# A ternary feed-forward whose second weight is rounded one block earlier

### Which function is being tuned?

```python
def weight_quant(w):
    scale = 1.0 / jnp.clip(jnp.mean(jnp.abs(w)), 1e-05)
    return jnp.clip(jnp.round(w * scale), -1.0, 1.0) / scale

def bitlinear158(x, w, b):               # w1: 1024 x 256, w2: 256 x 1024
    xq = act_quant(rms_norm(x))          # rows rounded to 8 bits
    return jnp.einsum('bsd,od->bso', xq, weight_quant(w)) + b

h = jax.nn.silu(bitlinear158(x, w1, b1))
h = jax.nn.gelu(h, approximate=False)
h = layer_norm(h, ln_g, ln_b)
return bitlinear158(h, w2, b2)
...
# the recurrence ahead of it
x = x + _wkv(time_decay, time_first, _layernorm(x), ctx)
x = x + _L0_ffn_ref(_layernorm(x), w1, b1, ln_g, ln_b, w2, b2)
```

### Which lines change?

The three rounding operations of the second weight move from the start of GpSimd's second block into the first block, still behind the scales. ScalarE's copies of the turned second weight and of the shift rows move from ahead of gelu to behind it. At the recurrence's start the queue waits until the two small vectors have landed before it issues the feed-forward's loads.

```diff
--- before.py
+++ after.py
@@ -610,6 +610,7 @@
             def _(sp):
                 sp.dma_start(rate[:, :], time_decay).then_inc(in_, 16)
                 sp.dma_start(first[:, :], time_first).then_inc(in_, 16)
+                sp.wait_ge(in_, 32)
                 ahead(sp)
 
             @block.tensor
@@ -992,6 +993,17 @@
                 for g in range(1, NG):
                     farthest(g)
 
+            @block.gpsimd
+            def _(pool):
+                pool.wait_ge(scaled, 1)
+                nc.gpsimd.tensor_scalar(W2[:, :, :], W2[:, :, :], scale[:, 1:2], ROUND, ALU.mult,
+                                        ALU.add).then_inc(w2_ternary, 1)
+                pool.wait_ge(w2_ternary, 1)
+                nc.gpsimd.tensor_scalar(W2[:, :, :], W2[:, :, :], ROUND, 1.0, ALU.subtract,
+                                        ALU.min).then_inc(w2_ternary, 1)
+                pool.wait_ge(w2_ternary, 2)
+                nc.gpsimd.tensor_scalar(Q2[:, :, :], W2[:, :, :], -1.0, None, ALU.max).then_inc(w2_ternary, 1)
+
         with ExitStack() as banks, nc.Block() as block:
             turn_bank = [banks.enter_context(nc.psum_tensor(f"ffn_turn_bank{k}", [P, H], BF16)) for k in range(2)]
             z_bank = [banks.enter_context(nc.psum_tensor(f"ffn_z_bank{k}", [P, H], F32)) for k in range(2)]
@@ -1113,15 +1125,6 @@
 
             @block.gpsimd
             def _(pool):
-
-                pool.wait_ge(scaled, 1)
-                nc.gpsimd.tensor_scalar(W2[:, :, :], W2[:, :, :], scale[:, 1:2], ROUND, ALU.mult,
-                                        ALU.add).then_inc(w2_ternary, 1)
-                pool.wait_ge(w2_ternary, 1)
-                nc.gpsimd.tensor_scalar(W2[:, :, :], W2[:, :, :], ROUND, 1.0, ALU.subtract,
-                                        ALU.min).then_inc(w2_ternary, 1)
-                pool.wait_ge(w2_ternary, 2)
-                nc.gpsimd.tensor_scalar(Q2[:, :, :], W2[:, :, :], -1.0, None, ALU.max).then_inc(w2_ternary, 1)
                 pool.wait_ge(residual_read, NB)
                 nc.gpsimd.tensor_tensor(X[:, :, :], X[:, :, :], B2[:, :].unsqueeze(1).to_broadcast([P, NB, D]),
                                         ALU.add).then_inc(shifted, 1)
@@ -1201,14 +1204,14 @@
 
                 tiles(act, lagging(keep, silu))
                 silu(NB - 1, 1)
+                act.wait_ge(silu_done, NB)
+                tiles(act, gelu)
                 for o in range(CH):
                     act.wait_ge(w2_turned, o + 1)
                     nc.scalar.activation(W2T[:, :, o * P:(o + 1) * P],
                                          turn_bank[o][:, :].rearrange("p (c o) -> p c o", c=HC),
                                          ACT.Copy).then_inc(w2_kept, 1)
-                act.wait_ge(silu_done, NB)
                 nc.scalar.activation(z_bank[0][:, :], B[:, :], ACT.Copy).then_inc(shift_kept, 1)
-                tiles(act, gelu)
                 act.wait_ge(aggregated, 2 * NB)
                 nc.scalar.activation(root[:, :], hmv[:, :, 1], ACT.Sqrt, bias=eps[:, :]).then_inc(rooted, 1)
 
```

### What does the profiler show before the change?

The page is one execution under the profiler, slowest core; times in us unless marked ns, Lnnn a source line. Parts: engine busy times, 40 slices in busy tenths (PEclk is TensorE's granted clock), DMA queues, the critical chain, the costliest instruction groups (busy, mean ns, idle before and its releaser), DMA issues. The chain is left out here.

```text
span 1768.0 us, 21395 instructions
## 1 busy us (share of the span) xinstructions
PE 1403.2 (79%) x6824; PEld 1057.5 (60%) x6824; DVE 1040.9 (59%) x1522; ACT 741.9 (42%) x1616; POOL 702.1 (40%) x623
## 2 busy tenths in 40 slices
PE   3899999999996453305768888767179999999997
PEld 3788988989885222104323223357157888888886
DVE  5344444444443778787489999779955333333333
ACT  3344444444443664876555545324033332333221
POOL 2322333332210333280166556379734343434332
PEclk8999999999997785858789999889579999999999
DMA  6311122020002000000000000010110101010001
GB/s 185 78 49 30 20 49 48 0 47 0 0 0 69 18 1 0 0 0 6 8 1 1 0 0 0 14 35 1 49 49 1 49 1 49 1 49 0 0 0 48
DMA packets 38216, 42.17 MB, mean 24 GB/s; under 512 B 4880, under 2 KB 34496, under 8 KB 38016
## 3 DMA queue, kind: packets, MB, share of 16 engines
q1 hardware_dynamic: 38144, 41.30, 8.4%
HBM read 39.19 MB, written 2.10 MB: 23 GB/s over the span
## 5 line engine op out<-in xcount | busy, mean ns | idle before, releaser
L2036 POOL TENSOR_TENSOR moe_hidden_rest<-moe_hidden,moe_hidden_head 128x512 fp32r<-128x512 f32 x100 | 129.8, 1298 | 279.2 <-ACT moe_hidden_head L1977 279.2
L360 POOL TENSOR_TENSOR attn_probs<-attn_probs,attn_inverse_sums 128x512 f32<-128x512 f32 x64 | 66.7, 1042 | 352.7 <-DVE attn_inverse_sums L514 352.7
L2150 DVE TENSOR_TENSOR moe_scaled<-moe_silu,moe_value_bank 128x512 f32<-128x512 f32 x88 | 60.6, 688 | 237.5 <-PE moe_value_bank L1876 234.7
L2001 ACT ACTIVATE moe_silu<-moe_gate_bank 128x512 f32<-128x512 f32 x100 | 59.8, 598 | 303.1 <-PE moe_gate_bank L1876 303.1
L1535 POOL TENSOR_TENSOR s_u<-s_dx,s_b_rows 128x1024 f32<-128x1024 f32 x64 | 151.5, 2369 | 88.8 <-ACT s_b_rows L1506 84.8
L1563 DVE TENSOR_TENSOR_SCAN s_h<-s_decay,s_u 128x1024 f32<-128x1024 f32 x64 | 146.1, 2283 | 8.4 <-ACT s_decay L1515 8.3
L1464 PE MATMUL s_y_bank<-s_hc,all_ident 128*128 128x512 f32 x256 | 135.9, 656 | 2.5 <-ACT s_y L1496 1.5
L558 ACT ACTIVATE attn_probs<-attn_s_bank,attn_neg_max 128x128 f32<-128x128 f32 x256 | 90.6, 366 | 66.9 <-DVE attn_neg_max L507 66.9
L531 ACT ACTIVATE attn_probs_turned<-attn_t_bank 128x512 f32<-128x512 f32 x64 | 38.2, 597 | 167.1 <-PE attn_t_bank L398 167.1
L500 DVE TENSOR_SCALAR attn_keys<-attn_k_bank,attn_bk 128x512 f32<-128x512 f32 x64 | 48.0, 751 | 72.9 <-PE attn_k_bank L379 72.9
L1515 ACT ACTIVATE s_decay<-s_delta,s_a 128x508 f32<-128x508 f32 x128 | 82.4, 681 | 6.6 <-DVE s_h L1563 6.6
(11 more groups left out here) (336 smaller groups left out, 4102.2 us busy)
## 6 DMA issues: line engine op xcount, KB each, us to landing
moe_raw<-in_moe_gate SPq DMA_DIRECT2D x5, 640.0 KB, 4.0
moe_raw<-in_moe_value SPq DMA_DIRECT2D x5, 640.0 KB, 5.2
moe_raw<-in_moe_down SPq DMA_DIRECT2D x5, 640.0 KB, 7.0
all_x<-in_x SPq DMA_DIRECT2D x4, 512.0 KB, 5.5
all_y<-in_ctx SPq DMA_DIRECT2D x1, 2048.0 KB, 12.5
attn_codes<-in_L_attn_wq_codes SPq DMA_DIRECT2D x8, 256.0 KB, 2.5
attn_scales<-in_L_attn_wq_scales SPq DMA_DIRECT2D x32, 64.0 KB, 3.2
attn_codes<-in_L_attn_wk_codes SPq DMA_DIRECT2D x8, 256.0 KB, 3.9
```

The lines of the kernel that those rows point to most:

```text
L360: nc.gpsimd.tensor_tensor(PR[:, j, :, :], PR[:, j, :, :], RS[:, j, :].unsqueeze(2).to_broadcast([P, GB, T]), ALU.mult).then_inc(probs_made, 1)
L2036: nc.gpsimd.tensor_tensor(HL[:, r, :], hidden[:, r, :], HH[:, r, :].bitcast(F32), ALU.subtract).then_inc(hl_made, 1)
```

### What were the times without the change?

| what | us |
|---|---|
| time, median of 3 (lowest to highest) | 1769.87 (1767.92 to 1772.11) |
| the profiled execution: its time, its span | 1769.8, 1768.0 |
| mean granted TensorE clock, share of full speed | 0.902 |
| recurrence: start of its block | 563.5 |
| feed-forward: start of the first block | 659.2 |
| ready scales (end of L987) | 664.8 |
| last work of the first block (L933) | 679.9 |
| GpSimd rounds the second weight (L1118, L1121, L1124): starts | 680.27, 682.32, 689.54 |
| the same: durations | 1.98, 7.13, 5.37 |
| neighbour VectorE operation on 16 columns (L1037) | 0.17 |
| gelu of 16 tiles (L1200): start, duration | 736.21, 15.26 |
| statistics of the same tiles on VectorE (L1063): start, duration | 737.29, 19.09 |
| ScalarE idle ahead of the next root (L1213), for VectorE | 4.98 |

### What was predicted before the run?

The prediction took the feed-forward's two blocks as one chain of VectorE and ScalarE work, with TensorE mostly waiting. Its terms, -10.4 + 5.5 - 2.9 = -7.8 us, gave 1762.0 us, range 1757.5 to 1767.0.

### Faster or slower?

New time over old: 0.9936, so faster.

The changed kernel took 1760.25 us (1758.92 to 1761.81) beside 1770.4 us for the kernel before, 10.15 us less by the medians: a ratio of 0.9936, 95% interval 0.9914 to 0.9957, or 7.6 to 15.2 us less. The profiled execution has a span of 1758.4 us instead of 1768.0, with a mean granted TensorE clock of 0.906 instead of 0.902.

A forecast was written before the change was run, and what follows sets the result against it.

The forecast's parts named there:

- chain of small row factors: Second block: without GpSimd's rounding beside them, four VectorE operations fall from 11.17 to about 0.7 us, some 10.4 us gained.
- the neighbour: Second block: an operation of the same shape as the four slow ones, taking 0.17 us.
- Given back in the first block: First block: two negated means fall on the second and third rounding operations, each waiting 2 to 3.5 us, about 5.5 us back.
- Behind gelu: Between silu and gelu: copies and shift rows move to where ScalarE waits 4.98 us for VectorE's statistics, 2.9 us gained.
- The recurrence's loads: Recurrence's start: VectorE reaches the decay rate without idle time, so an earlier arrival of the loads gains nothing.
- The forecast's way to 1773 us: First block: mutual hold-up makes rounding take about 31 us, the block ends some 16.5 us later; no separate chance given.

### Why was the prediction right in its causes, and where its sizes were off?

The main cause of the measured gain is that GpSimd's rounding of the second weight no longer runs beside VectorE's chain of small row factors in the second block. In the three traces that have the rounding there, the chain's last operation ended within 0.03 us of GpSimd's third, and the stretch from the first block's end to the first quantise fell from 15.04 to 4.63 us, 10.41 us, when the rounding was moved. The forecast had 10.4 us for it, four operations of 11.17 us falling to 0.7; they fell to 0.74. One premise of it was weaker than it looked: the neighbour whose 0.17 us stood for the price without GpSimd had itself run inside GpSimd's second operation (it started at 686.93 us, GpSimd ended at 689.45), just behind the product that was held for 3.73 us. That the four are cheap without GpSimd was shown only by the changed kernel. With the rounding alone moved the kernel took 1764.58 instead of 1771.87 us, 7.3 us less and the larger part of the change's 10.15 us.

Given back in the first block: the forecast had 5.5 us, from two of VectorE's negated row means held there by GpSimd's second and third rounding operation; it was 5.10 us. The count and the places were right, and so was the statement that GpSimd would end inside the block (677.80 us; the block's last work ended at 683.96). The sizes of the two were not: each was put at 2 to 3.5 us lost. The operations took 4.72 and 3.54 us, since both were held until GpSimd's operation ended; of that, 3.45 and 1.64 us were lost between the start of the mean and the following statistics, because the operation behind it started under the hold. One is at the top of the forecast's span, the other below it, and that the sum came out near is luck: the two misses balanced. With the negated means made by ScalarE the first block took 20.29 instead of 25.80 us with the rounding still in it, which shows that nothing else of VectorE's there was held.

That agrees with the Trainium skill, "SBUF — State Buffer", section "Who interferes with whom": a VectorE operation with two inputs in SBUF, or in a mode that uses both its port pairs, contends with a GpSimd operation that reads SBUF, and one with at most one input in SBUF outside those modes does not. In this trace the matrix sum with one input in PSUM, the statistics and the maxima passed at 1.18 to 1.41 us, and the small products of two SBUF operands, the small scalings and the means were held for 1.51 to 4.72 us; in which mode the scalings and the means ran, no row shows. The section has the one that comes second wait for the whole of the other's operation: the scalings and the means did, within 0.04 us, while some products were let through up to 2.6 us before GpSimd's end, and there the measurement decides.

Behind gelu: 2.9 us were forecast for ScalarE's copies of the turned weight and the shift rows, 2.75 us came. With these alone moved behind gelu the stretch from the last silu to gelu's table load was 1.08 instead of 3.82 us, and the distance from that load to the next square root stayed at 22.82 us, because VectorE's statistics of 19.09 us end after ScalarE's copies.

The recurrence's loads: no gain was forecast, and with the queue's wait alone the kernel took 1771.85 us beside 1771.87. VectorE reaches the decay rate from its own statistics without idle time.

The forecast's way to 1773 us, in which GpSimd and VectorE slow each other through the whole first block, did not come about: GpSimd's three operations took 1.98, 7.09 and 5.37 us there, as before.

The sum: -7.8 us forecast, -8.06 us in the stretches that the change works on, -10.15 us by the medians (interval 7.6 to 15.2). The profiled executions differ by 9.6 us, 1.5 us beyond the sum, and the forecast had no term for these. Of them 0.84 lie in the tile loop: TensorE's granted clock rose to 2.4 GHz some 5 us into it in both kernels, but in the kernel before it fell back (0.56 in the window from 8 to 11.4 us), while in the changed kernel it stayed up. It stayed up too with the rounding alone moved, and fell back with the copies alone moved; but with the queue's wait alone, and with the negated means made by ScalarE, it rose only some 10 us into the loop, so whether the change itself brings the difference stays open. The other 0.7 us are 1.87 us less ahead of the recurrence, where the change does nothing, 0.80 us more in the recurrence, and 0.38 us more behind the square root. The recurrence took 95.36 to 96.98 us over the six traces, the longest with the rounding alone moved and the loads as before, so its 0.80 us can't be put down to the queue's wait.

### What carries over to other kernels?

Where an operation of a few columns takes microseconds in the trace, look at what GpSimd does in the same moment: the price goes by the time that is left of GpSimd's operation, here up to its end, and not by the size of the victim, so a chain of such operations is best kept clear of GpSimd as a whole. Whether moving GpSimd's work under another stretch pays depends on the VectorE operations there that it can hold; one tiny operation for each group of tiles, left on VectorE, cost half of what the move had gained, and giving it to ScalarE shortened the block by 5.5 us. Work that an engine does ahead of a long pass can stand behind it for nothing if another engine is the slower one in that pass.

### What did the runs show of the hardware that had not been expected?

GpSimd's three rounding operations work on the same 128x2048 elements and take 1.98 us (multiply and add), 7.09 us (subtract and minimum) and 5.37 us (maximum, to bf16). Whether the first of them holds VectorE is not shown: of the kinds that were held, only one product of two SBUF operands met it, in its last 0.13 us, and ran in 0.18 us.

The hold doesn't always last to the end of GpSimd's operation. In the kernel before, a product was released 4.57 us into the second operation's 7.13, and another 3.67 us into the third's 5.37; with ScalarE's copies alone moved it was 4.53 and 3.66 us. Behind that moment the next product ran in 0.17 us beside the second operation, while the scaling after it was held for 2.35 us, to the operation's end. In the changed kernel the operation behind the held mean started at 4.44 and 3.58 us into them, but ended only with them. The same moments come back in every run in which something was held; what GpSimd does at them was not tried.
